# Four-layer convolution stack on one core: single-pass key, value and gate products in the last layer, sums of the state-space layer on ScalarE

## The chip, the core and the metric

The kernel runs on one core of a Trainium2 chip. Its engines are TensorE (PE; PEld is its weight load), VectorE (DVE), ScalarE (ACT), GpSimd (POOL) and SyncE (SP), which here only issues DMAs. Each engine runs its own instructions in order, and they wait for each other by semaphores. The metric is the device time of one execution in microseconds; lower is better.

## The reference

The input is 8 images of 384 channels by 32 x 32 (1024 columns), all in float32. Each layer takes the group-normalised result of the one before and adds its input back: x = x + layer(groupnorm(x)). The change touches layers 1 and 3.

```python
def _L1_conv_ref(x, ...):            # state-space layer
    fx = _layernorm(u, ln1_g, ln1_b)
    Bu = einsum('ph,blh->blp', B_bar, fx);  xs = associative_scan(binop, (lam_el, Bu))
    y = gelu(2.0 * real(einsum('hp,blp->blh', Cc, xs)) + D * fx) + fx
    fy = _layernorm(y, ln2_g, ln2_b)
    z1, z2 = split(fy @ W_enc.T);  return (z1 * gelu(z2)) @ W_dec.T + fy

def _L3_conv_ref(x, ...):            # last layer
    k, v = x_seq @ Wk.T, x_seq @ Wv.T;  r = sigmoid(x_seq @ Wr.T)
    h = r * (wkv_scan(real_w, u, k, v) + flip(wkv_scan(real_w, u, flip(k), flip(v)))) * 0.5
    hn = (h - mean(h)) * rsqrt(var(h) + 1e-05) * ln_g + ln_b
    out_g = hn @ Wo.T
    y = leaky(conv3x3(x, conv_w) * bn + bn_b)
    return out_g * gamma_g + y * gamma_s
```

## The kernel before

The four layers run one after the other: attention, state-space, depthwise convolution and last layer, each in a block of its own with a barrier at its end. A layer goes through the 8 images in turn. A tile has 128 partitions (channels) by 1024 columns; three tiles are an image (CT = 3), and a half is 512 columns, which is one PSUM bank. The order on every engine is written out by hand.

The state-space layer (`s5_layer`) is pipelined over images: in pass i an engine works on images i, i+1 and i+2. Its two products of the second half, `fill_enc` (L1618, L1623), are already made of float32 values split in a high and a low part of type float32r, nine single passes for one bank; the low part of the input is made on VectorE (`lows`, L1362) from the whole value that is also the residual (`xres`), which VectorE (L1353, first half) and ScalarE (L1265, second half) write. VectorE adds the decoded product to the residual (`outputs`, L1464), takes statistics of the result (L1470) for the depthwise layer's norm, and of the next input (L104). PE's banks are a ring of four: a product waits until what stood in its bank four products ago has been read.

The last layer (`rwkv_layer`) is a loop of 8 passes over one program. PE goes through RING: 12 products "kv" (keys and values, three tiles by two halves each), 6 products "gate", and 12 of a transformed 3 x 3 convolution ("conv"), mixed in this order: kv 0-5, conv 0, kv 6-9, conv 1, kv 10-11, conv 2-6, gate 0-5, conv 7-11. Then come six output products (L2574). The ring has six banks. A kv or gate product is three float32 matmuls (L2546), which the profile shows as six. ScalarE copies keys and values out of PSUM (L2210), makes the exponentials of the scan (L2227 to L2237), inverses (L2251, L2253) and gates (L2246). VectorE does six scans (two directions by three tiles) and what lies around them, and the sums of the four convolution products into `side` (L2414, L2420). `side` has one buffer for three tiles: VectorE bends it (L2430), adds it to the residual `xres` (L2432), and only then ScalarE's `keep_conv` (L2219) starts the next tile in it. At the end VectorE adds the six output products to `xres` (L2505), and SP stores it (L2169). SP loads the next input and the residual at the head of a pass (L2165, L2167). GpSimd has nothing to do in the loop.

Ahead of the loop VectorE transforms the convolution's weights (L2300, L2302, L2330, L2332), measures the first input (L104) and makes the four `mixes` (L2324) of it.

## Time and profile before

| | us |
|---|---|
| median of 3 runs | 4192.34 (4191.78 to 4193.42) |
| the profiled execution | 4192.26, its span 4190.5 |
| state-space layer, 1793 to 2591 | 798: PE busy 668.27, DVE 662.40, ACT 319.02 |
| last layer, 2880 to 4190.5 | 1310.5: PE busy 1272.96, DVE 1091.01, ACT 648.40 |
| one pass of the last layer | 160.35: PE 158.69, DVE 133.25, ACT 80.41 |

Times in the views are microseconds from the span's start. In a row of the timeline the square brackets say how long the engine had been idle before the instruction, and which instruction (engine, tile, line) ended that. `x` is the number of instructions merged in the row.

### The profile page before, as it was taken

How to read it: one execution, taken by the hardware profiler on the slowest of the kernel's cores; microseconds unless marked ns; L12 is line 12 of the kernel's file. 1: busy time of each engine (PE TensorE's matmuls, PEld its weight loads, DVE VectorE, ACT ScalarE, POOL GpSimd, SP SyncE). 2: the span in 40 equal slices, each digit the busy share in tenths (PEclk: the TensorE clock that was granted, in tenths of full speed). 3: DMA queues.
4: the chain of work that ended last, by engine and by line, in shares of the span. 5: the costliest groups of instructions: out<-in, count | busy, mean ns of one | idle time of the engine just before them, and what ended most of it. 6: DMA issues, size and time to landing. Idle time of an engine off the chain costs nothing. (4 is left out here: it accounts for less than half of the span.)

```text
span 4190.5 us, 54246 instructions
## 1 busy us (share of the span) xinstructions
PE 3797.6 (91%) x17274; PEld 2344.5 (56%) x17274; DVE 3078.0 (73%) x3175; ACT 2299.9 (55%) x3657; POOL 1395.3 (33%) x1140
## 2 busy tenths in 40 slices
PE   6999999999999999936999996565999999999999
PEld 5777778686868787613554553443444444444443
DVE  4768676767677675468999985256877877878888
ACT  2867677777768686734344422214554544544644
POOL 1857676766767575721112101231000000000000
PEclk8999999999999999967999998778999999999999
DMA  4333333343434242221212123684011011011010
GB/s 130 83 102 106 107 100 113 95 118 93 118 87 119 86 127 71 57 91 32 59 51 66 52 55 105 175 232 140 0 45 45 0 45 45 0 45 45 0 45 15
DMA packets 119468, 324.72 MB, mean 77 GB/s; under 512 B 46578, under 2 KB 48194, under 8 KB 110546
## 3 DMA queue, kind: packets, MB, share of 16 engines
q1 hardware_dynamic: 107282, 276.76, 21.7%
q0 software_dynamic: 10960, 37.38, 4.0%
q10 hardware_dynamic: 1008, 7.67, 0.6%
q8 instruction: 137, 2.24, 0.2%
q14 instruction: 81, 0.66, 0.1%
HBM read 203.12 MB, written 101.30 MB: 73 GB/s over the span
## 5 line engine op out<-in xcount | busy, mean ns | idle before, releaser
L439 POOL TENSOR_TENSOR probs_lo<-probs,probs_hi 128x512 fp32r<-128x512 f32 x848 | 1164.1, 1388 | 588.3 <-ACT probs L486 568.2
L552 DVE TENSOR_REDUCE maxima<-m_psum 128x1 fp32r<-128x1024 f32 x512 | 625.1, 1222 | 370.5 <-PE m_psum L730 369.7
L485 ACT ACTIVATE probs_hi<-s_psum 128x512 fp32r<-128x512 f32 x1024 | 614.0, 600 | 327.0 <-PE o_psum L759 220.0
L2539 PE MATMUL psum<-mixes,last_weights 128*128 128x512 f32 x1728 | 751.1, 592 | 0.0
L486 ACT ACTIVATE probs<-s_psum 128x512 f32<-128x512 f32 x1024 | 608.1, 594 | 0.0
L2539 PEld LDWEIGHTS psum<-mixes,last_weights 128*128 128x128 f32 x1728 | 327.5, 190 | 409.8 <-issue 409.8
L743 PE MATMUL s_psum<-q_all,k_hi 128*128 128x512 f32 x1024 | 430.5, 420 | 26.4 <-ACT probs L486 26.1
L759 PE MATMUL o_psum<-probs_lo,v 128*112 128x512 f32 x1024 | 412.1, 402 | 12.8 <-DVE probs_lo L634 7.9
L754 PE MATMUL o_psum<-probs_hi,v 128*112 128x512 f32 x1024 | 404.6, 395 | 0.0
L744 PE MATMUL s_psum<-q_all,k_lo 128*128 128x512 f32 x1024 | 404.5, 395 | 0.0
L2546 PE MATMUL psum<-xp,last_weights 128*128 128x512 f32 x864 | 383.0, 597 | 18.3 <-DVEq L2423 13.3
L730 PE MATMUL m_psum<-k_hi,q_all 128*128 128x512 f32 x1024 | 343.7, 417 | 24.5 <-DVE maxima L552 18.1
L730 PEld LDWEIGHTS m_psum<-k_hi,q_all 128*128 128x128 f32 x1024 | 289.6, 324 | 65.1 <-DVE maxima L552 27.3
L2546 PEld LDWEIGHTS psum<-xp,last_weights 128*128 128x128 f32 x864 | 162.1, 189 | 233.2 <-issue 208.1
L743 PEld LDWEIGHTS s_psum<-q_all,k_hi 128*128 128x128 f32 x1024 | 195.5, 191 | 121.0 <-ACT probs L486 97.3
L2014 PE MATMUL psum<-xt,last_weights 32*32 32x240 f32 (+3 forms) x5376 | 138.3, 465 | 112.2 <-issue 76.9
L759 PEld LDWEIGHTS o_psum<-probs_lo,v 128*112 128x112 f32 x1024 | 179.8, 176 | 87.9 <-POOL probs_lo L439 17.8
L744 PEld LDWEIGHTS s_psum<-q_all,k_lo 128*128 128x128 f32 x1024 | 194.2, 190 | 26.0
L634 DVE TENSOR_TENSOR probs_lo<-probs,probs_hi 128x512 fp32r<-128x512 f32 x176 | 193.5, 1100 | 18.4 <-ACT probs L486 17.1
L754 PEld LDWEIGHTS o_psum<-probs_hi,v 128*112 128x112 f32 x1024 | 179.6, 175 | 45.7
L2014 PEld LDWEIGHTS psum<-xt,last_weights 32*32 32x32 f32 x5376 | 96.8, 116 | 153.6 <-issue 101.7
L1644 PE MATMUL psum<-u,c_w 128*128 128x512 f32 x288 | 128.3, 605 | 25.5 <-DVE u L1448 25.5
(336 smaller groups left out, 6190.3 us busy)
## 6 DMA issues: line engine op xcount, KB each, us to landing
xin<-x SPq DMA_DIRECT2D x17, 1536.0 KB, 6.9
xin<-in_x SPq DMA_DIRECT2D x16, 1536.0 KB, 7.3
k_hi<-k_rows_hi SPq DMA_DIRECT2D x128, 192.0 KB, 3.4
k_rows_hi<-stage_hi SPq DMA_DIRECT2D x48, 256.0 KB, 2.1
k_rows_lo<-stage_lo SPq DMA_DIRECT2D x48, 256.0 KB, 2.3
q_rows_hi<-stage_hi SPq DMA_DIRECT2D x48, 256.0 KB, 2.2
q_rows_lo<-stage_lo SPq DMA_DIRECT2D x48, 256.0 KB, 2.5
k_lo<-k_rows_lo SPq DMA_DIRECT2D x64, 192.0 KB, 4.2
```

The source lines that it names most:

```text
L439: pool.tensor_tensor(probs_lo[:, u % RING, :], probs[:, u % RING, :], as_f32(probs_hi[:, u % RING, :]), ALU.subtract).then_inc(pool_low.ne ...
L485: nc.scalar.activation(probs_hi[:, u % RING, :], s_psum[:, u % 2, :], ACT.Exp, scale=SCALE)
L486: nc.scalar.activation(probs[:, u % RING, :], s_psum[:, u % 2, :], ACT.Exp, scale=SCALE).then_inc(exped.next(), 1)
L552: nc.vector.tensor_reduce(maxima[:, g % 2, tile:tile + 1], source, AX.X, ALU.max, negate=True).then_inc(rows_max.next(), 1)
L730: ins = nc.tensor.matmul(pair_of(other)[:, half, :], q_all[:, g % SLOTS, tile::KEYS], k_hi[:, g % SLOTS, cols_of(half)], start=True, stop= ...
L743: nc.tensor.matmul(s_psum[:, u % 2, :], k_hi[:, h % SLOTS, keys], q, start=True, stop=False)
L744: nc.tensor.matmul(s_psum[:, u % 2, :], k_lo[:, h % SLOTS, keys], q, start=False, stop=True).then_inc(scored.next(), 1)
L754: nc.tensor.matmul(o_psum[0:USED, half, :], v[:, tile, h, :], probs_hi[:, u % RING, :], start=(tile == 0), stop=False)
L759: nc.tensor.matmul(o_psum[0:USED, half, :], v[:, tile, h, :], probs_lo[:, u % RING, :], start=False, stop=(tile == KEYS - 1)).then_inc(wei ...
L2014: ins = nc.tensor.matmul(out[:, :, rows], bands[q * S:(q + 1) * S, g, channel, tap, 0:S], xt[q * S:(q + 1) * S, t % 2, g * GROUP + channel ...
L2539: ins = nc.tensor.matmul(bank, conv_w[:, t, down, factor, m * P:(m + 1) * P], mixes[:, factor, t, down:down + S, :].rearrange("p a b -> p ...
L2546: ins = nc.tensor.matmul(bank.rearrange("p (a b) -> p a b", b=S), weights[:, t, m * P:(m + 1) * P], rows_of(t, half), start=(t == 0), stop ...
```

## The change

In the state-space layer the statistics of the inputs (from image 3 on) and of the outputs are no longer taken by VectorE but summed by ScalarE, as two ACTIVATEs with an accumulator (Identity and Square): six of 1024 columns for an input (`input_sums`), four of 1536 for an output (`output_sums`). VectorE reduces the sums in two tiny instructions. ScalarE writes both halves of the whole value (`wholes`), VectorE adds two outputs before it makes the low parts, and gate 2 comes ahead of ScalarE's six `affine` instructions.

In the last layer the weights Wk, Wv and Wr are split in high and low parts once, stored to DRAM (with a copy of Wo), and fetched again in every pass into four slots which are the place of the four weights: slots 0 and 1 hold Wk's parts, then Wr's; slot 2 the high part of Wv; slot 3 the low part of Wv, then Wo. The input has a high part `xp_hi` (ScalarE, `keep_high`) and a low part `xp_lo` (VectorE, `keep_low`, in `xp`'s place), and a product is nine float32r matmuls. The residual is copied from input to output by one DMA in DRAM, and `side` (scaled by ScalarE, `scale_side`) and the output products (scaled by ScalarE out of PSUM into `v`) are added to it by accumulating DMAs which GpSimd issues one at a time, waiting for each. `keep_conv` of the next tile waits for the DMA that reads `side` (`side_free`), and the copy of a new value tile for the DMA that reads `v` (`out_free`).

The attention layer's semaphores are freed at the end of the depthwise layer and no longer at its own.

```diff
-            return Signal(ctx.enter_context(nc.semaphore(name)), per, head)
+            const["spent"].append(nc.alloc_semaphore(name))
+            return Signal(const["spent"][-1], per, head)
...
+            def wholes(i, half):
...
                 for t in range(CT):
-                    nc.scalar.activation(residuals[i % 2][:, t, cols(1)], y[:, t, cols(1)], ACT.Identity,
-                                         scale=rows["ln2_g"][:, t:t + 1], bias=rows["ln2_b"][:, t:t + 1]).then_inc(f_second_half.next(), 1)
+                    nc.scalar.activation(residuals[i % 2][:, t, cols(half)], y[:, t, cols(half)], ACT.Identity,
+                                         scale=rows["ln2_g"][:, t:t + 1], bias=rows["ln2_b"][:, t:t + 1]).then_inc(f_made.next(), 1)
...
+            def input_sums(i):
+                act.wait_ge(x_loaded, 16 * (i + 1))
+                for n in range(2 * CT):
+                    t, kind = n // 2, n % 2
+                    if n >= 2:
+                        act.wait_ge(x_summed.sem, x_summed.now() - 1)
+                    nc.scalar.activation(first_sums[:, 1 + kind, :], xin[:, t * T:(t + 1) * T], (ACT.Identity, ACT.Square)[kind],
+                                         accum_out=x_sums[:, kind, t:t + 1]).then_inc(x_summed.next(), 1)
...
+            def output_sums(i, half):
+                act.wait_ge(out_made.sem, out_made.at(CT * (half + 1), i))
+                for kind in range(2):
...
+                    nc.scalar.activation(first_sums[:, :, cols(half)], residuals[i % 2][:, :, cols(half)], (ACT.Identity, ACT.Square)[kind],
+                                         accum_out=out_sums[:, kind, half:half + 1]).then_inc(out_summed.next(), 1)
...
-                    highs(i)
+                    highs(i, 0)
+                    wholes(i, 0)
+                    highs(i, 1)
...
                     gates(i, 0, 1)
-                    wholes(i)
+                    wholes(i, 1)
                     gates(i, 1, 2)
+                if batch(i - 1):
+                    output_sums(i - 1, 1)
+                if batch(i):
+                    gates(i, 2, 3)
...
+                    gates(i, 3, 2 * CT)
+                if batch(i) and batch(i + 3):
+                    input_sums(i + 3)
...
+                        if n == 1 and batch(i):
+                            output_sums(i, 0)
...
-                if half == 0:
-                    if i >= 2:
-                        dve.wait_ge(stored, 16 * (i - 1))
-                    dve.wait_ge(scaled2.sem, scaled2.at(1, i))
-                    for t in range(CT):
...
                     dve.wait_ge(high_made.sem, high_made.at(nth, i))
+                    dve.wait_ge(f_made.sem, f_made.at(nth, i))
...
+                def scale_second():
+                    if here:
+                        scale(norm2, y, inv_made2, scaled2, i)
+                    if batch(i - 1):
+                        outputs(i - 1, EARLY, 2 * CT - 1)
+                    if here:
+                        lows(i, 0)
...
+            sp.dma_start(wo_dram, last.lin_w["Wo"]).then_inc(parts_stored, 16)
+            for n, name in enumerate(("Wk", "Wv", "Wr")):
+                sp.wait_ge(part_low.sem, part_low.at(n + 1))
+                for part in range(2):
+                    sp.dma_start(parts_dram[name, part], as_f32(parts[name, part])).then_inc(parts_stored, 16)
...
+            def load_k():
+                for part in range(2):
...
+            def load_v_low():
+                sp.dma_start(as_f32(slots[3][:, :, :]), parts_dram["Wv", 1]).then_inc(v_low_loaded, 16)
...
+                sp.dma_start(x_out[bass.ds(i, 1)].rearrange("a (p t) n -> p (a t n)", t=CT),
+                             x_in[bass.ds(i, 1)].rearrange("a (p t) n -> p (a t n)", t=CT)).then_inc(res_copied, 16)
...
-                sp.wait_ge(stored, i * 16 + 16)
-                sp.dma_start(xres[:, :, :].rearrange("p t n -> p (t n)"), x_in[bass.ds(i, 1)].rearrange("a (p t) n -> p (a t n)", t=CT)).then_inc(res_loaded, 16)
-                sp.wait_ge(out_made.sem, out_made.at(2 * CT, i))
-                sp.dma_start(x_out[bass.ds(i, 1)].rearrange("a (p t) n -> p (a t n)", t=CT), xres[:, :, :].rearrange("p t n -> p (t n)")).then_inc(stored, 16)
-            sp.wait_ge(stored, 16 * B + 16)
+                sp.wait_ge(product.sem, product.at(filled_at("kv", 4 * CT - 1), i))
+                for part in range(2):
+                    sp.dma_start(as_f32(slots[part][:, :, :]), parts_dram["Wr", part]).then_inc(r_parts_loaded, 16)
+                sp.dma_start(last.lin_w["Wo"], wo_dram).then_inc(wo_loaded, 16)
+                sp.wait_ge(product.sem, product.at(filled_at("gate", 2 * CT - 1), i))
+                load_k()
+                sp.wait_ge(mixed.sem, mixed.at(2 * CT, i))
+                load_v_low()
...
+            for i in range(B):
+                pool.wait_ge(res_copied, 16 * (i + 1))
+                for m in range(CT):
+                    target = x_out[i:i + 1].rearrange("a (p t) n -> t p (a n)", t=CT)[m]
+                    pool.wait_ge(side_scaled.sem, side_scaled.at(m + 1, i))
+                    pool.dma_start(target, side[:, :], accum_op=ALU.add).then_inc(side_stored, 16)
+                    pool.wait_ge(side_stored, 16 * (CT * i + m + 1))
+                    pool.sem_inc(side_free.sem, 1)
+                for m in range(CT):
+                    target = x_out[i:i + 1].rearrange("a (p t) n -> t p (a n)", t=CT)[m]
+                    pool.wait_ge(out_made.sem, out_made.at(2 * m + 2, i))
+                    pool.dma_start(target, v[:, m, :], accum_op=ALU.add).then_inc(out_stored, 16)
+                    pool.wait_ge(out_stored, 16 * (CT * i + m + 1))
+                    pool.sem_inc(out_free.sem, 1)
...
+            def keep_high(i):
+                for t in range(CT):
+                    ins = nc.scalar.activation(xp_hi[:, t, :], xin[:, t * T:(t + 1) * T], ACT.Identity, scale=gn.rstd[:, :], bias=gn.shift[:, :])
...
+            for name in ("Wk", "Wv", "Wr"):
+                nc.scalar.copy(parts[name, 0], last.lin_w[name]).then_inc(part_high.next(), 1)
...
+                        if n % 4 == 2:
+                            act.wait_ge(out_free.sem, out_free.at(t + 1 - CT, i))
...
+                    act.wait_ge(side_free.sem, side_free.at(m, i))
...
+                def scale_side(m):
+                    act.wait_ge(side_bent.sem, side_bent.at(m + 1, i))
+                    nc.scalar.activation(side[:, :], side[:, :], ACT.Copy, scale=cols["gamma_s"][:, m:m + 1]).then_inc(side_scaled.next(), 1)
...
                         keep_conv(1)
...
+                keep_high(i)
...
-                keep_conv(2)
+                scale_side(1)
...
+                keep_conv(2)
...
+                scale_side(2)
+                for n in range(2 * CT):
+                    m, half = n // 2, n % 2
+                    act.wait_ge(mixed.sem, mixed.at(n + 1, i))
+                    nc.scalar.activation(half_of(v[:, m, :], half), psum[:, (MIX + n) % BANK, :], ACT.Copy,
+                                         scale=cols["gamma_g"][:, m:m + 1]).then_inc(out_made.next(), 1)
...
+            for n, name in enumerate(("Wk", "Wv", "Wr")):
+                dve.wait_ge(part_high.sem, part_high.at(n + 1))
+                nc.vector.tensor_tensor(parts[name, 1], last.lin_w[name], as_f32(parts[name, 0]), ALU.subtract).then_inc(part_low.next(), 1)
...
+            def keep_low(i):
+                dve.wait_ge(xp_high.sem, xp_high.at(1, i))
+                dve.wait_ge(mixes_made.sem, mixes_made.at(4, i))
+                for t in range(CT):
+                    inner = (slice(1, S + 1), slice(1, S + 1))
+                    ins = nc.vector.tensor_tensor(xp_lo[:, t, inner[0], inner[1]], xp[:, t, inner[0], inner[1]],
+                                                  as_f32(xp_hi[:, t, :]).rearrange("p (a b) -> p a b", b=S), ALU.subtract)
+                ins.then_inc(xp_low.next(), 1)
...
+            dve.wait_ge(parts_stored, 16 * 7)
...
+            keep_low(None)
...
-                sum_side(2, 1)
                 for half in range(2):
...
+                sum_side(2, 1)
                 sum_side(2, 2)
...
+                bend(2)
...
-                add_side(2)
...
-                    nc.vector.scalar_tensor_tensor(at, psum[:, (MIX + n) % BANK, :], cols["gamma_g"][:, m:m + 1],
-                                                                      at, ALU.mult, ALU.add).then_inc(out_made.next(), 1)
+                keep_low(i)
...
-                        weights = lin_w["Wr" if kind == "gate" else "Wk" if n % 4 < 2 else "Wv"]
-                        for t in range(CT):
-                            ins = nc.tensor.matmul(bank.rearrange("p (a b) -> p a b", b=S), weights[:, t, m * P:(m + 1) * P],
-                                                   rows_of(t, half), start=(t == 0), stop=(t == CT - 1))
+                        if (kind, n) == ("kv", 0):
+                            pe.wait_ge(k_parts_loaded, i * 32 + 32)
+                        if (kind, n) == ("kv", 2):
+                            pe.wait_ge(v_high_loaded, 16)
+                            pe.wait_ge(v_low_loaded, i * 16 + 16)
+                        if (kind, n) == ("gate", 0):
+                            pe.wait_ge(r_parts_loaded, i * 32 + 32)
+                        high, low = slots[2:4] if kind == "kv" and n % 4 >= 2 else slots[0:2]
+                        for x_low in range(2):
+                            for t in range(CT):
+                                for w in (high,) if x_low else (high, low):
+                                    moving = rows_of(xp_lo, t, half) if x_low else xp_hi[:, t, half * HALF:(half + 1) * HALF].rearrange(
+                                        "p (a b) -> p a b", b=S)
+                                    ins = nc.tensor.matmul(bank.rearrange("p (a b) -> p a b", b=S), w[:, t, m * P:(m + 1) * P], moving,
+                                                           start=(t == 0 and x_low == 0 and w is high), stop=(t == CT - 1 and x_low == 1))
...
-                pe.wait_ge(xp_made.sem, xp_made.at(0, i))
+                pe.wait_ge(xp_low.sem, xp_low.at(0, i))
...
+                        pe.wait_ge(wo_loaded, i * 16 + 16)
...
```

ScalarE in a pass of the state-space layer, from `y_hi` (the high part of the input) to the gates; `xres` is the whole value or residual, `f` the result of the first norm. Before:

```order
L878 ACTIVATE ln_inv<-ln_inv 128x512 x2
L1257 ACTIVATE y_hi<-y,ln_b_c,ln_g_c 128x512 x6
L875 ACTIVATE ln_inv<-norm_0,eps 128x512 x2
L878 ACTIVATE ln_inv<-ln_inv 128x512 x2
L1283 ACT_TABLE_LOAD
L1283 ACTIVATE gate<-psum 128x512
L1265 ACTIVATE xres_1<-y,ln_b_c,ln_g_c 128x512 x3
L1283 ACTIVATE gate<-psum 128x512
L1248 ACTIVATE f_1<-f_1,ln_b_c,ln_g_c 128x512 x6
L1283 ACTIVATE gate<-psum 128x512 x4
```

After:

```order
L1260 ACTIVATE y_hi<-y,ln_b_c,ln_g_c 128x512 x3
L1268 ACTIVATE xres_1<-y,ln_b_c,ln_g_c 128x512 x3
L1260 ACTIVATE y_hi<-y,ln_b_c,ln_g_c 128x512 x3
L876 ACTIVATE ln_inv<-norm_0,eps 128x512 x2
L879 ACTIVATE ln_inv<-ln_inv 128x512 x2
L1305 ACT_TABLE_LOAD
L1305 ACTIVATE gate<-psum 128x512
L1268 ACTIVATE xres_1<-y,ln_b_c,ln_g_c 128x512 x3
L1305 ACTIVATE gate<-psum 128x512
L1287 ACTIVATE first_sums,out_sums<-xres_0 128x3x512 x2
L1305 ACTIVATE gate<-psum 128x512
L1252 ACTIVATE f_1<-f_1,ln_b_c,ln_g_c 128x512 x6
```

The three whole values of the first half now stand between the two halves of `y_hi`, and two sums and gate 2 ahead of the six `f` instructions.

VectorE in the same pass, from the scaling of the second norm (`y<-y,ln_inv`) on; `hid` is a gate times its partner. Before:

```order
L882 TENSOR_TENSOR y<-y,ln_inv 128x3x512 x2
L1353 TENSOR_SCALAR xres_0<-y,ln_g_c,ln_b_c 128x512 x3
L1362 TENSOR_TENSOR y_lo<-xres_0,y_hi 128x512 x3
L1416 TENSOR_TENSOR prod<-u,tables 128x512
L1418 TENSOR_TENSOR u<-u,prod 128x512
L1420 TENSOR_TENSOR u<-u,prod 128x512
L1464 TENSOR_TENSOR xres_1<-xres_1,psum 128x512 x2
L1470 BN_STATS out_stats<-xres_1 128x6
L1464 TENSOR_TENSOR xres_1<-xres_1,psum 128x512
L1470 BN_STATS out_stats<-xres_1 128x6 x2
L1476 BN_AGGR x_moments<-out_stats 128x2
L1478 SCALAR_TENSOR_TENSOR x_moments<-x_moments 128x1
```

After:

```order
L883 TENSOR_TENSOR y<-y,ln_inv 128x3x512 x2
L1496 TENSOR_TENSOR xres_1<-xres_1,psum 128x512 x2
L1395 TENSOR_TENSOR y_lo<-xres_0,y_hi 128x512 x3
L1449 TENSOR_TENSOR prod<-u,tables 128x512
L1451 TENSOR_TENSOR u<-u,prod 128x512
L1453 TENSOR_TENSOR u<-u,prod 128x512
L1496 TENSOR_TENSOR xres_1<-xres_1,psum 128x512
L1487 TENSOR_TENSOR hid<-gate,psum 128x512
L1457 SCALAR_TENSOR_TENSOR z<-decay,u 128x1024
L1395 TENSOR_TENSOR y_lo<-xres_0,y_hi 128x512 x3
L1487 TENSOR_TENSOR hid<-gate,psum 128x512
L1373 TENSOR_REDUCE x_moments<-out_sums 128x2
```

The three TENSOR_SCALARs and the statistics are gone, two additions to `xres` stand ahead of `y_lo`, and the moments have moved behind the second `hid`.

ScalarE in the last layer where the second tile of the side branch is started, after the exponentials of the fifth scan. Before:

```order
L2237 ACTIVATE to_e<-to_e,top 128x1024
L2216 ISA
L2217 REGISTER_ALU
L2219 ACTIVATE side<-psum,bn_b,bn_scale 128x512
L2220 ACTIVATE side<-psum,bn_b,bn_scale 128x512
L2251 ACTIVATE to_e<-to_e 128x1024
L2252 REGISTER_ALU
L2253 ACTIVATE to_e<-to_e 128x1024
```

After:

```order
L2332 ACTIVATE to_e<-to_e,cap 128x1024
L2333 REGISTER_ALU
L2334 ACTIVATE to_e<-to_e,top 128x1024
L2318 ACTIVATE side<-side,gamma_s 128x1024
L2310 REGISTER_ALU
L2312 ACTIVATE side<-psum,bn_b,bn_scale 128x512
L2313 ACTIVATE side<-psum,bn_b,bn_scale 128x512
L2348 ACTIVATE to_e<-to_e 128x1024
```

The scaling of `side` stands ahead; the REGISTER_ALU row behind it belongs to the wait for the accumulating DMA, and the inverse `to_e<-to_e` is queued behind both.

## Rows read from the trace of the kernel before

**Rows 1.** Stretches: busy time of each engine, two layers, then one pass of each.

```profile
core 0: us, PE busy (x) PEld busy (x) DVE busy (x) ACT busy (x) POOL busy (x), PEclk, DMA share, GB/s
...
1793.00:2591.00 798.00, 668.27 (x1917) 364.12 (x1917) 662.40 (x854) 319.02 (x428) 131.07 (x103) 0.92 0.20 57
...
2880.00:4190.50 1310.50, 1272.96 (x2962) 559.38 (x2962) 1091.01 (x940) 648.40 (x734) 3.36 (x12) 0.99 0.08 30
2286.04:2371.06 85.02, 79.99 (x235) 43.65 (x234) 78.07 (x100) 37.27 (x50) 14.94 (x11) 1.00 0.22 62
3222.40:3382.75 160.35, 158.69 (x371) 69.74 (x371) 133.25 (x115) 80.41 (x91) 0.00 (x0) 1.00 0.07 29
```

**Rows 2.** Timeline of SP (start, us, engine, line, operands, idle before): the last store.

```profile
4184.00 0.36 SPq L2169 DMA_DIRECT2D out<-xres  x1
```

**Rows 3.** Timeline of PE, last layer, fourth pass; bank of side sums.

```profile
3404.53 10.51 PE L2546 MATMUL psum<-xp,last_weights 128*128 128x512 f32 x24
3414.87 7.89 PE L2539 MATMUL psum<-mixes,last_weights 128*128 128x512 f32 x18
...
3481.45 2.85 PE L2546 MATMUL psum<-xp,last_weights 128*128 128x512 f32 x6 [1.66 <-DVEq L2423]
3484.14 23.34 PE L2539 MATMUL psum<-mixes,last_weights 128*128 128x512 f32 x54
```

**Rows 4.** Timeline of VectorE, last layer, same pass.

```profile
3417.73 1.23 DVE L2394 TENSOR_TENSOR k<-to_f,to_e 128x1024 f32<-128x1024 f32 x1 [4.01 <-ACT to_e L2253]
...
3459.28 1.28 DVE L2432 SCALAR_TENSOR_TENSOR xres<-side,gamma_s,xres 128x1024 f32<-128x1024 f32 x1
...
3470.97 1.22 DVE L2396 TENSOR_TENSOR to_f<-to_f,to_e 128x1024 f32<-128x1024 f32 x1
...
3488.42 1.23 DVE L2394 TENSOR_TENSOR k<-to_f,to_e 128x1024 f32<-128x1024 f32 x1 [3.28 <-ACT to_e L2253]
...
3505.28 0.69 DVE L2438 TENSOR_TENSOR v<-v,k 128x512 f32<-128x512 f32 x1
```

**Rows 5.** Timeline of PE, state-space layer: products of enc_w, waits.

```profile
2313.58 0.51 PE L1618 MATMUL psum<-y_hi,enc_w_hi 128*128 128x512 f32 x1 [1.90 <-DVE xres L1464]
...
2315.76 0.39 PE L1618 MATMUL psum<-y_hi,enc_w_hi 128*128 128x512 f32 x1
...
2317.82 0.39 PE L1618 MATMUL psum<-y_hi,enc_w_hi 128*128 128x512 f32 x1
...
2346.36 15.72 PE L1644 MATMUL psum<-u,c_w 128*128 128x512 f32 x36 [1.13 <-DVE u L1448]
```

**Rows 6.** Timeline of ScalarE, last layer, same pass: value copy, side branch.

```profile
3415.07 0.59 ACT L2210 COPY k<-psum 128x512 f32<-128x512 f32 x1 [2.00 <-PE psum L2546]
...
3460.68 0.83 ACT L2219 ACTIVATE side<-psum,bn_b,bn_scale 128x512 f32<-128x512 f32 x1 [0.68 <-DVE xres L2432]
```

**Rows 7.** Landings of the accumulating DMAs (state-space layer), issue line L1214.

```profile
DMA to landing us min/median/max: 5.3/7.7/10.4
```

**Rows 8.** DMA issues: a plain load of 576 KB.

```profile
xres<-in_L_conv_W_dec SPq DMA_DIRECT2D x1, 576.0 KB, 4.1
```

**Rows 9.** Timeline, start of the last layer: ScalarE, VectorE, PE.

```profile
2883.46 1.28 ACT L2201 ACT_TABLE_LOAD   x1 [15.68 <-POOL eps L2179]
...
2880.06 3.76 DVE L2300 TENSOR_TENSOR last_weights<-last_weights 128x3456 f32<-128x3456 f32 x1 [4.65 <-PEq L1733]
...
2899.81 7.15 DVE L2324 TENSOR_TENSOR mixes<-xp 128x1632 f32<-128x1632 f32 x4
...
2897.52 18.44 PE L2546 MATMUL psum<-xp,last_weights 128*128 128x512 f32 x36 [4.98 <-ACT xp L2195]
```

**Rows 10.** Timeline of VectorE, state-space layer, from the first gate product on.

```profile
2317.14 0.68 DVE L1454 TENSOR_TENSOR hid<-gate,psum 128x512 f32<-128x512 f32 x1
...
2328.98 0.69 DVE L1454 TENSOR_TENSOR hid<-gate,psum 128x512 f32<-128x512 f32 x1 [3.23 <-ACT gate L1283]
```

**Rows 11.** Timeline of ScalarE, same stretch.

```profile
2313.85 0.60 ACT L1283 ACTIVATE gate<-psum 128x512 f32<-128x512 f32 x1
```

193 lines of the change are left out of this document (103 added, 90 removed).

## The prediction

> **What bounds the kernel now.** I read the busy time by stretches first, then the timelines of single engines; busy shares alone do not tell which wait ends last. In the state-space layer PE is busy 668.27 of 798 us and VectorE 662.40; in a full pass of 85.02 they have 79.99 and 78.07, so neither bounds alone: each waits a little for the other. In the last layer a pass takes 160.35 us, PE busy 158.69 and VectorE 133.25 [rows 1]. There the reader is to see that PE looks like the bound, but that VectorE's chain ends within 1.3 us of it. The last of the sums over tiles that PE's means need ends at 3505.28 + 0.69 = 3505.97 [rows 4]; PE's convolution products, which end just ahead of the means, started at 3484.14 and take 23.34, so they end at 3507.5 less the overlap [rows 3]. A PE that is made faster therefore soon finds VectorE. VectorE itself waits 4.01 us at 3417.73, for an inverse that ScalarE makes behind its copy of the tenth key or value product [rows 4, 6], and 3.28 us at 3488.42, for the inverse behind gate 5; gate 5 waits 1.66 us for VectorE's sums of the side branch [rows 3, 4].
>
> The profiled execution took 4192.26 us, span 4190.5; the median is 4192.34, so the sum is made against 4192.3.
>
> **State-space layer.** PE waits 1.90 us for an output addition behind which VectorE had statistics, and 1.13 us for the turned-out states [rows 5]. Removed from VectorE per pass are three scalings and twelve statistics; added to ScalarE (37.27 busy of 85.02 [rows 1]) are three scalings, six sums of 1024 and four of 1536 columns. The two outputs that now come first end PE's 1.90. What becomes late next is gate 0: three `wholes` at 0.6 to 0.7 (the 512-wide gate took 0.60 [rows 11]) stand ahead of it, of which 1.65 push it, so it ends at 2313.85 + 0.60 + 1.65 = 2316.1; the first `hid` (gate 0 times its partner) can start there, against 2317.14 before. From 2317.14 VectorE needs 29.2 us to the turned-out states at 2346.3, 3.23 of them waiting for a gate [rows 5, 10]; so 25.9 of work. To this come 1.6 for waiting on two output sums (1536 columns each, 1.5 to 1.7, by the 0.60 of 512) and 0.5 for gate 4 behind them. PE's products of `c` then start at 2344.3 instead of 2346.36: 2.0 per full pass, five of them make 10, the first pass (shorter) 1.5 and the last two, without ScalarE's input work, 2.5 and 2.4. Together −16.4, taken as −16. Bounds: −52 in all if every wait of VectorE went (85.0 less 78.07, 6.9 a pass); and a loss of 2.2 a pass, +18, if all that is inserted on ScalarE ahead of its last gate (2.15 + 3.2 + 0.6 = 5.9) came on the path against the 3.7 that VectorE's waits and statistics free there.
>
> **Last layer, one pass.** (a) A product of three float32 matmuls takes (3414.87 − 3404.53)/4 = 2.585 us [rows 3]. Nine float32r matmuls on the same sizes stand in the state-space layer: from 2315.76 to 2317.82 is 2.06 [rows 5]. So 0.52 less a product, 18 a pass; 9.4 a pass if PE were the bound. It is not, past the 1.3 us above: what counts is what shortens VectorE's chain. That is ten products ahead of the copy that ends VectorE's wait of 4.01 [rows 4, 6]: −5.2 at PE, of which VectorE could use 4.0; the rest comes by its earlier copies. I take −5.2; bound 0 to −9.4.
> (b) Slots 0 and 1 are refilled behind the last kv and gate product and have over 20 us each. The low part of Wv can only be fetched behind the sixth output product and is needed by the third product of the next pass, 2 × 2.06 = 4.1 us on. A plain load of 576 KB landed after 4.1 [rows 8]; with issue and with the accumulating transfers beside it I take a stall of 1.0 a pass, bounds 0.2 and 3.
> (c) The residual's addition behind the side's bend leaves VectorE: −1.26 on its chain (1.28 in the row [rows 4]); the other two and the output additions lie in slack, as do their copies on ScalarE.
> (d) The new wait. `keep_conv(1)` may write `side` only when the first side transfer has landed. ScalarE had finished its exponentials at 3460.68 − 0.68 = 3460.0 [rows 6]; less 4.2 by (a) and (b) is 3455.8. Scaling 1.1, issue 0.1, landing 5.3, semaphore 0.2: 3462.5. The same kind of transfer in the state-space layer (accumulating into DRAM, 512 KB, but three in a row) landed after 5.3, 7.7 and 10.4 as minimum, median and maximum [rows 7]; a lone one has the bus to itself, so the value I take is the minimum. Then the two side copies 1.5 and the inverse 2.1, both queued behind the wait on ScalarE, end at 3466.2; VectorE's quotient (3470.97 [rows 4], shifted by −4.2 − 1.26) wants them at 3465.5. That costs +0.7. The second side transfer has 1.5 us of slack before `keep_conv(2)`. The three output transfers run one behind the other, 5.3 to 10 each; their tiles of `v` are written again 7, 23 and 35 us into the next pass: hidden.
> (e) Gate 5 is a product too, on the chain PE to ScalarE to VectorE: −0.5.
> Sum −5.2 + 1.0 − 1.26 + 0.7 − 0.5 = −5.2. Seven passes: −36.4.
>
> **Start and end of the last layer.** ScalarE waits for GpSimd until its table load at 2883.46 (1.28) and then copies three weights, 1152 columns each, some 1.2 (twice 0.59 for 512 [rows 6]); VectorE subtracts three times 1.3; its weight transform starts at about 2889.8 instead of 2880.06: +9.7. PE started at 2897.52 beside VectorE's work; now it waits until the four mixes (7.15) and `keep_low` (3.6) are done: 2899.81 + 9.7 + 7.15 + 3.6 = 2920.3, +22.8 to +23 [rows 9]. Less ten products at 0.52 and 0.6 for the first six, which took 18.44 instead of 6 × 2.585 = 15.5 (the engine had stood still before) and are now shorter, +17.4 at the tenth; less (c) and the rest, +16.3 at the end of the first pass. At the other end the last store was issued at 4184.00 and done within 7.5 us [rows 2]; now the last side transfer and three output transfers follow each other, and end some 11.8 behind PE: +4.3. So −36.4 + 16.3 + 4.3 = −15.8; bounds of these two together +14 to +35, the latter with transfers of 7.7.
> The copy of x in DRAM takes the place of a load and a store of the same size, and all transfers of before filled 7% of the DMA engines' time in a pass [rows 1]; I cost it and the attention layer's semaphores at nothing. If the copy were late, the first side transfer, over 60 us behind it, would be.
>
> **Forecast:** 4192.3 − 16 − 16 = 4160 us.
>
> **What the Trainium skill says of the transfers.** The landings here were 5.3 at least for 512 KB [rows 7]. The Trainium skill, page "DMA: Bandwidth & Descriptors", section "Anatomy of one DMA — SWDGE (gpsimd) path", has a fixed part of about 2 us and some 436 GB/s, an estimate of 3.2 us for this size; by that the wait of (d) would be covered and the sum near 4147. The row is longer and decides. The same page, section "Issuing engines are not separate DMA queues", says that transfers of all engines share the same 16 DMA engines; the trace of before has no reload beside an accumulation, so no row shows it; it is rival D.
>
> **Rivals.**
> A. PE bounds throughout: VectorE's chain shrinks enough with fewer operations, and all products count. Then 9.4 a pass (−66 in seven), 4.5 in each of eight state-space passes (−36), and +16 for start and end (20.6 less eight more products of 0.52): 4192.3 − 66 − 36 + 16 = 4106. Against it stands the 1.3 us. Chance .07.
> B. Slower, through the accumulating transfers: a side transfer of T us holds ScalarE ahead of `keep_conv(1)`, and VectorE behind it for T − 5.3 more; from T = 6.8 the second one, ahead of `keep_conv(2)`, comes on the path too, so 2 per pass for each us. The tail adds 4 (T − 5.3). For it speaks the median of 7.7, against it that those stood three in a row. At T = 7.7: 4160 + 8 × 3.3 + 9.6 = 4196; even from 7.5, slower by over 0.2% from about 7.9, and 4160 + 8 × 8.7 + 20.4 = 4250 at 10.4. The chance for T over 7 is .22, for slower by over 0.2% .18.
> C. The sums on ScalarE cost VectorE and PE as much as they free (gates come later by two sums of 1.6, and every second one is waited for): state-space 0, 4176. Chance .10, and in a tenth of it the loss of 2.2 a pass.
> D. The head of a pass stalls: the low part of Wv, behind output transfers, lands 3 us later: 7 × 3 = 21 more, 4181. Chance .13, half of it faster by over 0.2%.
> The forecast's own region, 4145 to 4180, has .48.
>
> **The numbers.** A measurement of this kernel can tell about 0.2% (8.4 us) from no change. Faster by more: the forecast .48, A .07, of C .09 and of D .06, .70; within: the rest of C and D and .04 of B, .12; slower: the other .18 of B. Range 4128 to 4205: the lower end is the forecast with transfers at 4.5 and twice the state-space gain; the upper B at 7.9.
>
> **What the profile after would show.** Products of nine matmuls 2.06 apart; a lone side transfer landing at 5 to 6; VectorE waiting under 1 us for `to_e` at the quotient that stood at 3470.97, and no longer 4.01 at the one that stood at 3417.73; PE ahead of the third product waiting about 1 us for the slot; PE starting its first product at about 2920; 155.1 from pass to pass; 83.0 in the state-space layer. The forecast is wrong by (a) if pass to pass is near 151 (A), by (d) if ScalarE is idle ahead of `side` by more than 8 us in every pass (B), by the state-space step if 85 stays (C), by (b) if PE waits 4 us or more at the head of every pass (D).

## The result: 4169.5 us, 0.5% faster; forecast 4160

| | before | after |
|---|---|---|
| median (5 runs each) | 4192.34 | 4169.48 (4169.14 to 4175.82) |
| ratio of the runs | | 0.9951, 95% interval 0.9937 to 0.9964 |
| profiled execution's span | 4190.5 | 4167.6 |

The gain is 22.9 us where 32 were forecast; the time lies inside the range of 4128 to 4205, and the kernel is faster, as was forecast. Where the gain came from is read first from the marks that separate the layers. The first fence has them in the trace of the changed kernel: GpSimd's first instruction of the state-space layer, the first load of the depthwise layer, the first load of the last layer (start in us from the span's start, duration, engine, line, operation, operands).

```profile
1793.22 0.98 POOL L992 IOTA u<- 128x1024 int32 x1 [22.30 <-POOLq L189]
...
2573.91 0.80 SPq L1819 DMA_DIRECT2D dw_in<-x  x2
...
2859.13 0.36 SPq L2204 DMA_DIRECT2D xin<-x  x1
```

The stretches between them, with a full pass of the state-space layer and two passes of the last layer behind, answer to [rows 1]. Columns as there.

```profile
1793.22:2573.91 780.69, 663.11 (x1917) 363.49 (x1917) 606.69 (x752) 413.58 (x576) 131.57 (x103) 0.92 0.21 58
...
2859.13:4167.60 1308.47, 1216.61 (x3394) 647.73 (x3394) 1062.66 (x898) 734.52 (x836) 44.39 (x60) 0.97 0.25 66
2286.04:2367.96 81.92, 79.28 (x235) 43.73 (x234) 69.49 (x85) 51.26 (x73) 14.95 (x11) 1.00 0.18 45
3354.15:3509.06 154.91, 150.47 (x426) 79.95 (x425) 128.82 (x110) 90.31 (x103) 5.12 (x6) 1.00 0.25 63
3509.06:3665.81 156.75, 152.83 (x426) 81.60 (x424) 128.69 (x110) 90.30 (x104) 5.12 (x6) 0.98 0.25 63
3460.00:3473.00 13.00, 10.61 (x32) 6.07 (x33) 9.65 (x9) 10.04 (x13) 0.00 (x0) 1.00 0.27 91
3615.00:3628.00 13.00, 11.24 (x28) 6.97 (x29) 8.08 (x7) 8.44 (x12) 0.00 (x0) 0.74 0.24 79
```

With the same marks in the trace of before (1792.9, 2591.3, 2880.1, 4190.5), the 22.9 us split as follows. "Head" is from the layer's first load to its first output product, "tail" from the first output product of the last pass to the end of the span.

| stretch | before | after | change | forecast |
|---|---|---|---|---|
| state-space layer | 798.3 | 780.7 | −17.6 | −16 |
| depthwise layer (same code) | 288.9 | 285.2 | −3.6 | 0 |
| last layer, head (first pass to its output products) | 165.1 | 181.9 | +16.9 | +16.3 |
| last layer, seven passes | 1122.5 | 1092.5 | −30.0 | −36.4 |
| last layer, tail | 22.9 | 34.1 | +11.2 | +4.3 |
| last layer | 1310.4 | 1308.5 | −1.9 | −15.8 |

The depthwise layer is the same in all kernels here, and took 277.3 to 290.1 us in the fourteen traces. Its change is therefore not counted for the change; and experiments on the last layer are compared below by that layer's own duration (first load to the end of the span), which is steadier than the whole time. The four traces that have the changed last layer as it stands gave 1308.5, 1307.2, 1307.8 and 1310.4, the two with the old one 1310.4 and 1308.1, so 3 us is what this reading can tell, and the −1.9 of the last layer is not clear of it.

**State-space layer, after.** First TensorE's timeline of one full pass, the `c` products and the first encoder product:

```profile
2251.67 15.72 PE L1664 MATMUL psum<-u,c_w 128*128 128x512 f32 x36 [1.39 <-DVE u L1481]
...
2298.68 0.79 PE L1638 MATMUL psum<-y_hi,enc_w_hi 128*128 128x512 f32 x1
```

And VectorE's timeline of the same pass, its waits for ScalarE:

```profile
2230.15 0.16 DVE L1373 TENSOR_REDUCE x_moments<-out_sums 128x2 f32<-128x4 f32 x1 [0.45 <-ACT first_sums L1287]
...
2237.07 0.69 DVE L1487 TENSOR_TENSOR hid<-gate,psum 128x512 f32<-128x512 f32 x1 [0.43 <-ACT gate L1305]
```

The first encoder product before, in the same view:

```profile
2308.36 0.80 PE L1618 MATMUL psum<-y_hi,enc_w_hi 128*128 128x512 f32 x1
```

TensorE's wait of 1.90 us ahead of the second encoder product [rows 5] is gone. From the first encoder product (2298.68) to the `c` products (2251.67 + 81.92 = 2333.6) it is now 34.9 us, where it was 38.0 (2308.36 to 2346.36); from the `c` products to the next encoder product it is 47.0 in both. The whole 3.1 of a pass lies where the forecast looked for it. The wait on the output sums (0.45) and the one on gate 4 (0.43) together are 0.88 where I had put 2.1; that difference of 1.2 is about the 1.1 by which a full pass is better than forecast.

**Last layer, after.** TensorE first: the first product of all, two starts of output products (3354.15, 3509.06) with gates 4 and 5 of the undisturbed pass between them (3460.27, 3464.78), and gates 4 and 5 of the next pass (3615.43, 3619.93). The time in brackets is the wait ahead, with what ended it.

```profile
2899.57 2.92 PE L2665 MATMUL psum<-xp_hi,lin_slot 128*128 128x512 f32 x6 [18.25 <-DVE xp_lo L2440]
...
3354.15 15.61 PE L2695 MATMUL psum<-k,last_weights 128*128 128x512 f32 x36
...
3460.27 1.66 PE L2665 MATMUL psum<-xp_hi,lin_slot 128*128 128x512 f32 x6 [2.33 <-DVEq L2543]
...
3464.78 1.65 PE L2665 MATMUL psum<-xp_hi,lin_slot 128*128 128x512 f32 x6 [2.12 <-DVEq L2543]
...
3509.06 15.61 PE L2695 MATMUL psum<-k,last_weights 128*128 128x512 f32 x36
...
3615.43 1.89 PE L2665 MATMUL psum<-xp_hi,lin_slot 128*128 128x512 f32 x6 [2.59 <-DVEq L2543]
...
3619.93 2.93 PE L2665 MATMUL psum<-xp_hi,lin_slot 128*128 128x512 f32 x6 [1.34 <-DVEq L2543]
```

What the reader is to see: in [rows 3] only gate 5 waited, 1.66 us. Now gates 4 and 5 wait, 2.33 and 2.12, both for VectorE. From 3354.15 to the next start of output products at 3509.06 it is 154.91; but the passes at its sides, and that of 3615, take 156.4 to 156.8, and in them six matmuls that take 1.66 after the wait in the undisturbed pass take up to 2.93. The granted clock is 1.00 in the undisturbed pass and 0.98 in the one behind it (rows above); in the 13 us around the gates it is 0.74 from 3615 on, against 1.00 from 3460 on: a part of that stretch ran at the lower of the two levels, 1.2 instead of 2.4 GHz, right behind TensorE's two waits. VectorE, same undisturbed pass:

```profile
3401.36 1.23 DVE L2514 TENSOR_TENSOR k<-to_f,to_e 128x1024 f32<-128x1024 f32 x1 [1.19 <-ACT to_e L2350]
...
3454.30 1.23 DVE L2516 TENSOR_TENSOR to_f<-to_f,to_e 128x1024 f32<-128x1024 f32 x1 [0.98 <-ACT to_e L2350]
3455.44 2.29 DVE L2494 TENSOR_TENSOR_SCAN num<-to_f,to_a 128x1024 f32<-128x1024 f32 x1
...
3458.76 0.75 DVE L2534 SCALAR_TENSOR_TENSOR side<-psum,bn_scale,side 128x512 f32<-128x512 f32 x1
...
3463.92 0.75 DVE L2534 SCALAR_TENSOR_TENSOR side<-psum,bn_scale,side 128x512 f32<-128x512 f32 x1
...
3471.28 1.22 DVE L2514 TENSOR_TENSOR k<-to_f,to_e 128x1024 f32<-128x1024 f32 x1 [2.81 <-ACT to_e L2350]
```

The wait of 4.01 [rows 4] has become 1.19, the one of 3.28 behind gate 5 has become 2.81, and a new one of 0.98 stands at the quotient, where 0.7 was forecast. The sums of the side branch that gates 4 and 5 wait for are at 3458.76 (with its partner done at 3460.2) and 3463.92: behind the quotient and the scan, in VectorE's own order.

The waits alone do not say where a pass became shorter. The pass can be cut at the points where its chain changes engine: TensorE's output products, ten key and value products and two convolution products up to VectorE's row at 3417.73 (now 3401.36), VectorE (with the wait for the side transfer in it) from there to gate 5 (3481.45, now 3464.78), and TensorE from gate 5 to the next output products. The output products ahead of [rows 3] started here; the next ones 160.36 later, at 3526.20:

```profile
3365.84 15.61 PE L2574 MATMUL psum<-k,last_weights 128*128 128x512 f32 x36
```

| stretch of a pass | before | after | change |
|---|---|---|---|
| output products to VectorE's row behind the tenth product's copy | 51.89 | 47.21 | −4.68 |
| from there to gate 5, VectorE's chain | 63.72 | 63.42 | −0.30 |
| gate 5 to the next output products | 44.75 | 44.28 | −0.47 |

The first is ten products, the last is one, each 0.47 shorter; between them stands VectorE's chain, nearly as long as before. The other seven products became shorter too, but they lie beside VectorE's chain, and most of what they save is what gates 4 and 5 now wait longer. ScalarE's timeline there, the scaling of `side` and the first instruction of `keep_conv(1)`:

```profile
3443.49 1.13 ACT L2318 ACTIVATE side<-side,gamma_s 128x1024 f32<-128x1024 f32 x1
3450.73 0.82 ACT L2312 ACTIVATE side<-psum,bn_b,bn_scale 128x512 f32<-128x512 f32 x1 [6.10 <-POOLq L2256]
```

The times from issue to landing of the 24 side transfers (L2254), of the nine loads of Wv's low part (L2217) and of the 24 output transfers (L2260), in this order:

```profile
DMA to landing us min/median/max: 5.2/5.5/5.7
...
DMA to landing us min/median/max: 3.7/3.8/6.8
...
DMA to landing us min/median/max: 5.2/5.6/14.5
```

`keep_conv(1)` waits 6.10 us. The side transfers land after 5.2 to 5.7, near the smallest of [rows 7], which I took; the reload lands after 3.8 (the 6.8 is the one ahead of the loop), and TensorE waits for it 0.4 us in one pass, 0.2 in another and not in the rest. The output transfers have an outlier that the forecast did not have: the second of the three took 13.2 to 14.5 us in each of the first seven passes, where SP issues the copy of the next residual and the load of the next input beside it, and 6.6 in the last, which has neither. It is hidden: the tile is written again only 23 us into the next pass. At the end of the kernel GpSimd's issues read, in its timeline:

```profile
4138.80 0.85 POOL L2254 DMA_DIRECT2D out<-side  x1 [15.73 <-ACT side L2318]
4144.83 0.86 POOL L2260 DMA_DIRECT2D out<-v  x1 [5.18 <-ACT v L2398]
4150.85 0.85 POOL L2260 DMA_DIRECT2D out<-v  x1 [5.17 <-DMA out<-v]
4157.97 0.86 POOL L2260 DMA_DIRECT2D out<-v  x1 [6.27 <-DMA out<-v]
```

One accumulating transfer is issued 6.0 to 7.1 us after the one before, and the span ends 9.6 behind the last issue: that transfer landed after 5.4, and 4.2 more pass to the end of the span. Before, the last store landed after 6.1, 0.4 us ahead of the end.

### The profile page after: what moved, and what is told of

It reads as the page before. It is cut to its first block and busy times, and to the rows that moved or that the text cites. A ratio compares the mean times of both kernels' runs of the same rounds, so it can differ in the third digit from the quotient of the medians.

```text
span 4167.6 us, 55398 instructions
## 1 busy us (share of the span) xinstructions
PE 3733.4 (90%) x17706; PEld 2429.3 (58%) x17706; DVE 2994.8 (72%) x3031; ACT 2481.1 (60%) x3907; POOL 1436.7 (34%) x1188
## 5 line engine op out<-in xcount | busy, mean ns | idle before, releaser
L2254 POOL DMA_DIRECT2D out<-side x24 | 20.5, 856 | 1072.1 <-ACT side L2318 1072.1
L2665 PE MATMUL psum<-xp_hi,lin_slot 128*128 128x512 f32 x864 | 243.5, 418 | 51.8 <-DVEq L2543 33.5
L760 PEld LDWEIGHTS o_psum<-probs_lo,v 128*112 128x112 f32 x1024 | 179.8, 176 | 87.5 <-POOL probs_lo L440 17.4
L2665 PEld LDWEIGHTS psum<-xp_hi,lin_slot 128*128 128x128 f32 x864 | 164.4, 192 | 111.4 <-DVEq L2543 41.1
L635 DVE TENSOR_TENSOR probs_lo<-probs,probs_hi 128x512 fp32r<-128x512 f32 x176 | 193.7, 1100 | 18.4 <-ACT probs L487 17.1
```

The costliest lines, as they stand in the source:

```text
L760: nc.tensor.matmul(o_psum[0:USED, half, :], v[:, tile, h, :], probs_lo[:, u % RING, :], start=False, stop=(tile == KEYS - 1)).then_inc(wei ...
L2665: ins = nc.tensor.matmul(bank.rearrange("p (a b) -> p a b", b=S), w[:, t, m * P:(m + 1) * P], moving, start=(t == 0 and x_low == 0 and w i ...
```

## The experiments

All are timed against the kernel before on the same chip. Its median was 4188.3 (`ss_only`, `last_only`, `filler`, `tail`), 4187.0 (`f32_prod`, `no_side0`, `bend_early`, `sums_early`) and 4190.4 (the last four), so the ratios compare better than the medians.

**1 and 2. Each half of the change alone.** `ss_only` takes the last layer as before, `last_only` the state-space layer as before:

```diff
 # ss_only: against the changed kernel
-def rwkv_layer(...):   # as changed
+def rwkv_layer(...):   # as before the change
 # last_only: against the changed kernel
-def s5_layer(...):     # as changed
+def s5_layer(...):     # as before the change
```

> Only the state-space part of the change, with the last layer as it was before. Theory from the trace of the changed kernel: the last layer starts 20.9 us earlier (2859.1 instead of 2880.0), and the two parts do not touch each other, so 4192.3 - 20.9 = 4171.4. Rival, the size of my forecast: -16, 4176.3. A second rival, that part of the 20.9 belongs to the last layer's earlier set-up: between the two.

Measured 4170.2, ratio 0.9956 (0.9941 to 0.9970); the state-space layer took 779.4 us, 18.9 less than before.

> Only the last layer's part of the change, with the state-space layer as it was before. Theory from the trace: the last layer takes 1308.5 instead of 1310.5 us, so 4190.3, within 0.2% of before. Rival, the sum of my forecast (-15.8): 4176.5.

Measured 4183.7, ratio 0.9986 (0.9977 to 0.9996); its last layer took 1307.8, its state-space layer 798.5. The two ratios multiply to 0.9942, beside 0.9951 for both: the halves do not touch each other. By the ratios the state-space layer has three quarters of the gain (18.4 us of 24.3), by the stretches nearly all of it (18.9 against 0 to 3 of the last layer). The sum of my forecast for the last layer, 4176.5, falls.

**3. Is it the clock?** `filler` puts work nobody needs into TensorE's two waits:

```diff
+                    if RING[at] in (("gate", 4), ("gate", 5)):
+                        for _ in range(4):
+                            nc.tensor.matmul(norm_psum[:, 0, :], slots[0][:, 0, 0:P], xp_hi[:, 0, 0:HALF], start=True, stop=True)
                     fill(at)
```

> The changed kernel with four matmuls of 512 columns, whose result nobody reads, into the idle bank of the norm ahead of gate 4 and four ahead of gate 5 (TensorE waits there 2.3 and 2.1 us; the eight take about 1.9 in all, inside the waits). Theory: five of the seven passes are 1.4 to 1.8 us longer than the two of 154.9 because the granted clock falls to half for a moment after the two waits; with the filler the clock stays at 1.00 and all passes take 154.9: 4169.5 - 8 = 4161. Rival: the passes differ by the transfers or ScalarE, and the clock only follows: 4169.5 and passes as uneven as before. If the filler delays the gates instead: over 4172.

Measured 4158.1, ratio 0.9931 (0.9915 to 0.9948), the last layer 1299.3. The third pass of its trace, TensorE's timeline at gates 4 and 5:

```profile
3293.64 1.67 PE L2665 MATMUL psum<-xp_hi,lin_slot 128*128 128x512 f32 x6 [1.12 <-DVEq L2543]
...
3298.15 1.66 PE L2665 MATMUL psum<-xp_hi,lin_slot 128*128 128x512 f32 x6 [1.18 <-DVEq L2543]
```

And the stretch of that pass, in the columns of [rows 1]:

```profile
3187.81:3342.43 154.62, 152.32 (x433) 81.45 (x432) 128.70 (x110) 90.46 (x104) 5.11 (x6) 1.00 0.24 64
```

The waits that stay are 1.12 and 1.18, the clock is 1.00, and the seven passes took 154.6 to 154.9. The gates start 105.8 and 110.3 us into the pass, where it had been 106.1 and 110.6 without the filler: it costs nothing, and the last layer is 9.2 us shorter (8 to 11 against the four traces of the changed one). That five of seven passes were longer was the clock, shown by keeping TensorE busy in the two waits and changing nothing else in the program. Some 0.3 us of the gain of this pass is something else: ScalarE waited 5.84 instead of 6.10 for the side transfer; why is not shown.

**4 and 5. Where does the pass's gain come from?** `f32_prod` goes back to three float32 matmuls and keeps the residual by transfers:

```diff
-                        for x_low in range(2):
-                            for t in range(CT):
-                                for w in (high,) if x_low else (high, low):
-                                    ins = nc.tensor.matmul(..., w[:, t, ...], moving, ...)
+                        for t in range(CT):
+                            ins = nc.tensor.matmul(..., weights[:, t, m * P:(m + 1) * P], rows_of(xp, t, half), ...)
```

> The changed kernel with key, value and gate products in float32 again (three matmuls, no parts, no reloads, no stores ahead of the loop), the residual still by accumulating transfers. It gives the part of the residual alone: by my forecast (c) and (d), -1.26 and +0.7, a pass of 160.35 - 0.6 = 159.8, and the last layer takes 1310.4 - 4 + 11 (the longer end) = 1317. Rival: TensorE is the bound and the nine-matmul products count in full, so undoing them costs 18 x 0.47 = 8.5: a pass of 154.9 + 8.5 = 163.4. Second rival: the residual part alone brings nothing or costs, pass 160.4 or more.

Measured 4177.8, ratio 0.9979 (0.9969 to 0.9989), the last layer 1317.2. TensorE's timeline, gate 5 between two starts of output products:

```profile
3343.06 15.61 PE L2657 MATMUL psum<-k,last_weights 128*128 128x512 f32 x36
...
3458.44 2.85 PE L2629 MATMUL psum<-xp,last_weights 128*128 128x512 f32 x6 [1.51 <-DVEq L2519]
...
3503.18 15.61 PE L2657 MATMUL psum<-k,last_weights 128*128 128x512 f32 x36
```

And VectorE's, its wait behind the tenth product and the one at the quotient:

```profile
3394.95 1.23 DVE L2490 TENSOR_TENSOR k<-to_f,to_e 128x1024 f32<-128x1024 f32 x1 [4.01 <-ACT to_e L2330]
...
3447.95 1.23 DVE L2492 TENSOR_TENSOR to_f<-to_f,to_e 128x1024 f32<-128x1024 f32 x1 [1.04 <-ACT to_e L2330]
```

The pass is (3503.18 − 3343.06) = 160.12: the residual's part wins 0.2 of a pass (0.56 was forecast), and costs its longer tail once. The three stretches are 51.89, 63.49 and 44.74, so that part acts on VectorE's chain alone: the addition that left it, less the new wait of 1.04. The products then bring 160.1 − 154.9 = 5.2, and they do it in the two other stretches: 4.68 and 0.46. By TensorE's time it is the same sum: busy 158.69 of 160.35 before, with 1.66 waited; 154.91 − 2.33 − 2.12 = 150.46 after. It has 8.2 us less work and waits 2.8 longer, and both waits are for VectorE's side sums.

`no_side0` leaves out the accumulating transfer of the first side tile (so the output lacks it):

```diff
-                    pool.dma_start(target, side[:, :], accum_op=ALU.add).then_inc(side_stored, 16)
-                    pool.wait_ge(side_stored, 16 * (CT * i + m + 1))
+                    if m > 0:
+                        pool.dma_start(target, side[:, :], accum_op=ALU.add).then_inc(side_stored, 16)
+                        pool.wait_ge(side_stored, 16 * ((CT - 1) * i + m))
```

> The changed kernel with the accumulating transfer of the first side tile left out (its part is missing in the output), so ScalarE does not wait 6.1 us for it ahead of keep_conv(1). Theory: VectorE's wait of 0.8 to 1.2 at the quotient goes, and with it as much per pass, 7 to 8 us in all; the last layer takes 1301 instead of 1308.5 and the gates' waits shrink by 1. Rival: the wait lay beside other work: 1308. Third: the granted clock stays full as the waits get shorter, and 8 more go: 1293.

Measured 4149.5, ratio 0.9912 (0.9895 to 0.9930), the last layer 1293.4. An undisturbed pass is 153.8, so the wait on the transfer costs 1.1. Gate 4 waits only 1.25, and the clock stays up in six of eight passes. The third expectation is the one met: both add up.

**6. The same without leaving anything out.** `bend_early` makes the transfer start earlier, in ScalarE's idle time ahead of the fifth exponentials:

```diff
                         for part in range(1, 4):
                             sum_side(0, part)
+                        bend(0)
-                    if n == 3:
-                        bend(0)
...
+                    if n == 3:
+                        scale_side(0)
                     if n + 1 < ITEMS:
                         exps(n + 1)
```

> The changed kernel, all transfers kept, with VectorE's bend of side tile 0 directly behind its sums and ScalarE's scaling ahead of the exponentials of the fifth scan (it idles 6.9 us there), so that the transfer lands before keep_conv(1). Theory: as without the transfer, about 1 us per pass: 1301. Rival: the scaling delays the exponentials of the fifth scan by 1.1, which eats it: 1308.

Measured 4157.9, ratio 0.9933 (0.9916 to 0.9949), the last layer 1296.3, six of the seven passes 154.0 to 154.1 and one 155.6. The sum of two gains again: 1 us of waiting a pass, and most of the clock's falls.

**7. The order on VectorE.** `sums_early` moves two calls:

```diff
                     weigh_values(n)
+                    if n == 4:
+                        sum_side(1, 1)
+                        sum_side(1, 2)
                     if n > 0:
                         quotient(n - 1)
```

> The changed kernel with VectorE's sums 1 and 2 of side tile 1 ahead of the fourth quotient instead of behind the numerator scan and the current of the fifth item. Theory: TensorE's waits of 2.3 and 2.1 ahead of gates 4 and 5 are set by these sums and go; the clock stays full; VectorE's wait of 2.8 to 4.4 for the inverse behind gate 5 shrinks by 2 to 3, so a pass takes about 152.5 and the last layer 1308.5 - 8 x 3.8 = 1278. Rival: only the clock is won, passes 154.9: 1299. Rival: sums ahead of the scan lie on VectorE's chain (2.3 more, only 1.0 covered) and cost as much: 1308.

Measured 4123.6, ratio 0.9855 (0.9834 to 0.9876), the last layer 1266.7: better than the theory by 11. One pass, TensorE's timeline behind the gates:

```profile
3440.39 23.44 PE L2646 MATMUL psum<-mixes,last_weights 128*128 128x512 f32 x54 [0.32 <-ACT to_e L2343]
```

VectorE at the wait that was 2.81, and then the stretch of the pass:

```profile
3446.27 1.23 DVE L2514 TENSOR_TENSOR k<-to_f,to_e 128x1024 f32<-128x1024 f32 x1 [0.94 <-ACT to_e L2350]
```

```profile
3332.03:3482.55 150.52, 150.20 (x425) 80.03 (x424) 128.73 (x110) 90.37 (x105) 5.12 (x6) 1.00 0.26 65
```

TensorE is busy 150.20 of 150.52 us and waits 0.32 (for ScalarE's gate); VectorE's wait is 0.94. The seven passes take 150.5 to 150.8, 9.7 less than before. TensorE bounds them, as in my rival A, which the changed kernel as it stands does not reach because two short sums stand behind the quotient and a scan in VectorE's chain. The size of A, 9.4 a pass, is met in part by chance: 18 products at 0.47 are 8.4, and 1.3 more is the wait of 1.66 at gate 5 that the kernel before already had and of which 0.32 is left. What the new order alone would bring the kernel before was not tried.

**8, 9. The tail.** `tail` issues the three output transfers as they are made, in every pass; `last_tail` only in the last (there the same `dma_start` with a semaphore of its own for each tile, under `if i == B - 1`, waited for behind the loop):

```diff
-                    pool.dma_start(target, v[:, m, :], accum_op=ALU.add).then_inc(out_stored, 16)
-                    pool.wait_ge(out_stored, 16 * (CT * i + m + 1))
-                    pool.sem_inc(out_free.sem, 1)
+                    pool.dma_start(target, v[:, m, :], accum_op=ALU.add).then_inc(out_stored[m], 16)
+                for m in range(CT):
+                    pool.wait_ge(out_stored[m], 16 * (i + 1))
+                    pool.sem_inc(out_free.sem, 1)
```

> The changed kernel with the three accumulating transfers of v issued as soon as each tile is made, each with its own semaphore, and waited for behind the third. Theory: behind the last product the transfers stand in a row; the third is issued at 4158.0 though its tile was made at 4149.8, so 8.1 us earlier and, with landings of up to 7.8 instead of 5.6 for three at once, a gain of 6 to 8: 4162. Rival: three at once share the DMA engines and the end comes only 2 us earlier (4167.5), or they delay the reload of Wv's low part at the head of each pass, so that TensorE waits there and the passes get longer: 4170 or more.

Measured 4192.8, ratio 1.0011 (0.9998 to 1.0025), the last layer 1329.9. TensorE's timeline at the third product of a pass:

```profile
3367.47 2.42 PE L2666 MATMUL psum<-xp_hi,lin_slot 128*128 128x512 f32 x6 [2.52 <-DMA lin_slot<-Wv_part]
```

And the landings of the nine loads of Wv's low part:

```profile
DMA to landing us min/median/max: 5.6/6.7/7.9
```

The reload of Wv's low part lands after 6.7 instead of 3.8 (medians), TensorE waits 1.4 to 3.8 for it at the head of each pass, and the matmuls behind run slower: the granted clock was 0.62 from 3367.47 to 3372.00. The ten runs lie between 4178.0 and 4206.2, and the trace is that of the shortest. That is my rival D, made real by taking away what kept it off: GpSimd's waiting between the transfers.

> The changed kernel with the three accumulating transfers of v issued without waiting for each other in the last pass alone, where nothing follows that they could hold up. Theory: the stretch behind the first output product, 34.1 us in the changed kernel, falls by 6 to 8 (the third transfer is issued 8 earlier and lands slower beside the two others and the last reload); nothing else moves: 4162. Rival: three at once land as late as one behind the other, 4168.

Measured 4167.3, ratio 0.9950 (0.9934 to 0.9967), the last layer 1305.0. GpSimd's last issues in the timeline (`x2` are two at once):

```profile
4142.26 1.73 POOL L2261 DMA_DIRECT2D out<-v  x2 [5.10 <-ACT v L2403]
4147.64 0.85 POOL L2261 DMA_DIRECT2D out<-v  x1 [3.65 <-ACT v L2403]
```

The third transfer is issued 4147.64 − 4131.01 = 16.6 us behind the start of the last output products, where it had been 4157.97 − 4133.50 = 24.5, so 7.9 earlier. But three at once, beside the last reload, land after 8.6 (median) instead of 5.6. The tail is 29.8 instead of 34.1 (32.9 in the repetition below): 3 to 4 us, half of what was expected, and not seen in the whole time, whose ratio is that of the changed kernel.

**10. The changed kernel again.**

> The changed kernel once more, as a measure beside the others of this call: 4169.5 by the first timing, its last layer 1308.5 us with four to six passes of seven at 156.3 to 156.8 and the rest at 154.9. If the passes are all 154.9, the falls of the clock are not a trait of the kernel.

Measured 4167.5, ratio 0.9951 (0.9935 to 0.9968), the last layer 1307.2, with four passes at 156.4 to 156.7, one at 155.8 and two at 154.9 and 155.1. The falls of the clock are a trait of the kernel; which passes they hit is not. Nor does a fall always cost: in the pass of 154.9 the clock was down during gate 4 (0.91 over 18 us there), and gate 5 then waited 0.91 instead of 2.11, so that the pass was no longer.

**11. What the sums cost ScalarE.** `short_sums` takes 8 columns a tile in place of 512 (the moments are then wrong, the instructions and waits the same):

```diff
-                    nc.scalar.activation(first_sums[:, :, cols(half)], residuals[i % 2][:, :, cols(half)], (ACT.Identity, ACT.Square)[kind],
+                    nc.scalar.activation(first_sums[:, :, half * HALF:half * HALF + 8], residuals[i % 2][:, :, half * HALF:half * HALF + 8], ...
```

> The changed kernel with ScalarE's two ACTIVATEs of an output sum over 8 columns a tile instead of 512 (wrong moments, same instructions and waits). Theory: of the 2.1 us that I had counted for them in a full state-space pass VectorE really waits 0.45 + 0.43, so a pass falls from 81.9 by 0.9 at most and the state-space layer by 6: 4163. Rival: TensorE sets the pass (79.3 of 81.9 busy), and nothing changes. Rival: the sums cost their full 3.2 on ScalarE in every pass: -20.

Measured 4167.1, ratio 0.9949 (0.9932 to 0.9966), the state-space layer 776.4 against 778.8 in the repetition of the same call: 2.4 less. Two starts of `c` products:

```profile
2007.95 15.61 PE L1664 MATMUL psum<-u,c_w 128*128 128x512 f32 x36
...
2089.21 15.72 PE L1664 MATMUL psum<-u,c_w 128*128 128x512 f32 x36 [0.83 <-DVE u L1481]
```

This full pass takes 81.26 and the four behind it 81.35 to 81.39, instead of 81.92. The sums are nearly covered: 0.5 to 0.7 of the 0.88 that the waits show came back. The whole time does not show it (4167.5 in the repetition).

**12. All three together.** `best` is the diffs of 6, 7 and `last_tail` in one.

> The changed kernel with VectorE's sums 1 and 2 of side tile 1 ahead of the fourth quotient, the bend of tile 0 and its scaling early, and the last pass's transfers without waits between them. Theory: the three add up: 1266.7 - 7 x 0.9 - 7 = 1253 for the last layer, 4110 in all. Rival: with the gates no longer late, VectorE's wait at the quotient was already covered by the sums, and the early bend brings nothing: 1260, 4116.

Measured 4125.0, ratio 0.9844 (0.9828 to 0.9860), the last layer 1262.6, six passes 150.6 to 150.8 and one 151.2. The whole is above both expectations by more than the last layer is, as the depthwise layer took 288.8 in this trace. Beside `sums_early` (ratio 0.9855, interval overlapping) the passes are the same; the 4 us are the tail's (29.1 against 34.0). The rival was right on the early bend: the quotient's wait had been covered by the sums already. One line shows how near the reload now is, TensorE's timeline at the third product of the pass of 151.2:

```profile
3512.33 1.66 PE L2669 MATMUL psum<-xp_hi,lin_slot 128*128 128x512 f32 x6 [0.33 <-DMA lin_slot<-Wv_part]
```

## Why the forecast was right where it was, and where it was not

- *State-space layer, −16.* The size was right; −17.6 in the profiled pair and −18.9 in `ss_only`. The path was as described, gate 0 coming late included, but two sizes were off and nearly cancel: the term of 2.1 for waiting on sums and gate 4 was 0.88, so five full passes at 3.1 make 15.5 where I had 10, and the first and the two last brought 2 where I had 6.4. Rival C falls.
- *Start, +16.3.* Right: 16.9. TensorE started 40.4 us into the layer (2899.57 − 2859.13), where it had been 17.4 (2897.52 − 2880.10): +23.0, as forecast.
- *(a), −5.2.* The way was right: the ten products ahead of VectorE's row at 3417.73 count in full, and they made −4.68. That VectorE's wait there shrank by only 2.8 is no limit, as its earlier instructions came earlier too. The size was too large because a product became 0.47 shorter and not 0.52: its pitch is 2.117, not the 2.06 of the state-space layer.
- *(b), +1.0.* This stall did not come: 0.4 and 0.2 us in two passes, nothing in the rest, and no mark in the stretches of the pass above. The reload landed after 3.8, two products take 2 × 2.12 = 4.24. `tail` shows what it costs when this cover is gone.
- *(c) and (d), −1.26 and +0.7.* Together −0.56 forecast; VectorE's stretch gives −0.30, `f32_prod` −0.2. The addition's place on the chain was right, and the wait for the side transfer too; its size was 0.98 instead of 0.7 (1.04 in `f32_prod`; taking the transfer away wins 1.1).
- *(e), −0.5.* Right: −0.47 behind gate 5. VectorE's wait for the inverse there went from 3.28 to 2.81.
- *The sum of a pass, −5.2.* The undisturbed pass made −5.4. That the two agree so well is in part luck: the 1.0 of (b) that did not come makes up for what (a), (c) and (d) were too large by.
- *What the passes left out: the clock.* This is the first step that failed. The forecast looked for VectorE's limit at the means (the 1.3 us) and not at the gates, where both gate 4 and gate 5 now wait for side sums behind the quotient and the scan (3458.76 and 3463.92), and it has no term for TensorE's clock. Behind the two waits the clock falls in most passes. Undisturbed passes would have made 7 × 5.4 = 38; the falls took 8 of it, and 30 were measured where 36.4 were forecast.
- *End, +4.3.* Mis-sized: +11.2, the second step that failed. To end 11.8 behind TensorE the four transfers must step by some 5.5 us (an estimate from the rows at 4138.80 to 4157.97 and the span); issue to issue it is 6.0 to 7.1, and behind the last landing come 4.2 us more to the end of the span, where it had been 0.4. The step of 7.1 is the transfer beside which the last pass reloads Wv's low part for nobody; it landed after 6.6. What the 4.2 are is not shown.
- *Rival B.* The accumulating transfers were the risk I gave most weight. A side transfer lands after 5.2 to 5.7, and the median of 7.7 of [rows 7] stood with three in a row; three at once in `tail` and `last_tail` had medians of 8.8 and 8.6. But "the bus to itself" was true of the side transfers only: the output transfer beside the residual's copy and the input's load took 13.2 to 14.5, more than the 10 of my bound, and was hidden all the same. By the Trainium skill's page "DMA: Bandwidth & Descriptors", section "Anatomy of one DMA — SWDGE (gpsimd) path", my estimate for this size was 3.2; the traces say 5.2 at least, and the measurement decides. The same page's section "Issuing engines are not separate DMA queues", that what different engines issue shares the same DMA engines, is what `tail` shows: the reload from SP at 6.7 instead of 3.8 when GpSimd's transfers run beside it.

What stays open: what decides in which passes the clock falls, what fills the last 4.2 us of the span, and why the depthwise layer, whose code is the same, takes between 277 and 290 us.

## What to carry to other kernels

When an engine is made faster, look through its whole pass for each wait that it will run into, and above all for waits on short instructions that stand behind long ones in another engine's order: moving two sums ahead of the quotient and a scan gave some 41 us (1307.2 or 1308.5 to 1266.7), more than the whole change. Cut the pass where its chain changes engine, and compare the stretches before and after: that tells which part of a saving is on the chain, and the length of a single wait does not. A transfer chain that is hidden in a loop has its full length in the last pass; count it from issue to issue, with the exit. And before the waits between transfers are taken away, ask which other transfer they had kept clear.

## What the hardware showed that I had not expected

Two waits of TensorE of 2.3 and 2.1 us with 2.1 us of products between them were followed in most passes by a stretch at the lower clock, which made the pass up to 1.8 us longer. Waits of 1.25 and 2.11 (`no_side0`) were followed by one in two of eight passes, waits of 1.40 and 2.11 (`bend_early`) also in two of eight, and waits of 1.1 to 1.7 and 1.2 (`filler`) in none. Four matmuls whose result is thrown away, put into each wait, were free, and the last layer was 9 us shorter with them.

A product of nine float32r matmuls was 2.12 us in the last layer where it was 2.06 in the state-space layer [rows 5]. TensorE's timeline of one product and the start of the next, after:

```profile
3373.84 1.55 PE L2665 MATMUL psum<-xp_hi,lin_slot 128*128 128x512 f32 x6
3375.22 0.89 PE L2665 MATMUL psum<-xp_lo,lin_slot 128*128 128x512 f32 x3
3375.95 1.55 PE L2665 MATMUL psum<-xp_hi,lin_slot 128*128 128x512 f32 x6
```

And the last three matmuls of the product in the state-space layer, before:

```profile
2317.14 0.85 PE L1623 MATMUL psum<-y_lo,enc_w_hi 128*128 128x512 f32 x3
```

The six matmuls with the high part take 1.38 in both (3375.22 − 3373.84; 2317.14 − 2315.76 with [rows 5]); the three with the low part take 0.73 here and 0.68 there. The whole difference is in these three. They are the ones that read 32 of every 34 columns, out of `xp`'s padded rows; whether that is the reason was not tried.
